# VectorE's side work dealt out one operation to a turn in an attention and feed-forward kernel on eight cores

### What does this kernel compute?

```python
x = x + attn(_layernorm(x))             # x: (4, 4096, 2048)
x = x + ffn(_layernorm(x))

def attn(x):                            # three tiers with 4, 8 and 12 heads, dk = 64
    Q, K, V = x @ W_Q, x @ W_K, x @ W_V
    K = K + low_rank(x, FK, PK); V = V + low_rank(x, FV, PV)      # tiers 0 and 1
    scores = where(causal, Qh @ Kh.T / sqrt(64), -1e30)
    return concat(softmax(scores) @ Vh) @ W_O

def ternary_quantize(w):
    scale = mean(abs(w))
    return clip(round(w / (scale + 1e-5)), -1.0, 1.0)

def ffn(x):                             # another layernorm, then
    return einsum('bsi,oi->bso', layernorm(x, gamma, beta), ternary_quantize(weight)) + bias
```

### What does the change do?

The two statistics of a half tile become two jobs, each of 512 columns (L1 has four parts), and the padding turns behind them shrink from two to one. The sum of absolute values is taken over 512 columns at a time instead of 1024, with one partial sum each, so `absacc` has 64 columns. The first ternary comparison (WL) and the second (W2) of 512 columns become jobs of their own. The next load of the staging buffer (X) follows the last job that reads the half. The first product of D6 becomes an event D6a, due one turn earlier than D6, except in the last round. The length of a use in turns is as before from use 8 on; an earlier use has eight jobs instead of seven.

```diff
--- before.py
+++ after.py
@@ -300,16 +300,16 @@
         if kind == "x":
             after = e + 4 if e == 4 else e + 1
             xs = [[("X", after, 0)], [("X", after, 1)]] if e == 4 or e >= 8 else [[], []]
-            self.jobs += [[("L1", e, 0)], [("L1", e, 1)], [("L2", e)], [], []]
+            self.jobs += [[("L1", e, i)] for i in range(4)] + [[("L2", e)], []]
             self.jobs += [[("L4", e, 0)] + xs[0], [("L4", e, 1)] + xs[1]]
             if e >= 8:
-                self.jobs += [[], [], []]
+                self.jobs += [[], []]
         elif kind == "w1":
-            self.jobs += [[("W1", e, 0), ("X", e + 1, 0)], [("W1", e, 1), ("X", e + 1, 1)], [], [], []]
+            self.jobs += [[("W1", e, 0)], [("W1", e, 1), ("X", e + 1, 0)], [("W1", e, 2)], [("W1", e, 3), ("X", e + 1, 1)], []]
         else:
             xs = [[("X", e + 1, 0)], [("X", e + 1, 1)]] if e + 1 < len(XUSES) else [[], []]
-            self.jobs += [[("W2", e, 0)], [("W2", e, 1)] + xs[0], [("W2", e, 2)], [("W2", e, 3)] + xs[1] + [("WS", e)]]
-            self.jobs += [[], [], [], []]
+            for i in range(4):
+                self.jobs += [[("WL", e, i)], [("W2", e, i)] + (xs[i // 2] if i % 2 else []) + ([("WS", e)] if i == 3 else [])]
 
     def unit_done(self, n):
         u = UNITS[n]
@@ -409,8 +409,8 @@
             self.add("X", e, 1)
         for e in range(5):
             if e < 4:
-                self.add("L1", e, 0)
-                self.add("L1", e, 1)
+                for i in range(4):
+                    self.add("L1", e, i)
                 self.add("L2", e)
             if e > 0:
                 self.add("L4", e - 1, 0)
@@ -496,6 +496,7 @@
         if k + 1 == self.step0[a + 1]:
             self.add("OC", a)
             self.add("D1", a)
+            self.at(13 if a < NA - 1 else 4, "D6a", a)
             for i, later in ((3, 7), (4, 7), (5, 10), (6, 14), (7, 14)) if a < NA - 1 else ((3, 1), (4, 1), (5, 2), (6, 4), (7, 4)):
                 self.at(later, f"D{i}", a)
 
@@ -590,7 +591,7 @@
     nr2 = place("nr2", [128, 4], F32)
     nsc = place("nsc", [128, 4], F32)
     nnm = place("nnm", [128, 4], F32)
-    absacc = place("absacc", [128, 32], F32)
+    absacc = place("absacc", [128, 64], F32)
     abs1 = place("abs1", [128, 1], F32)
     onesf = place("onesf", [128, 128], F32)
     thr = place("thr", [128, 1], F32)
@@ -1318,13 +1319,13 @@
                     t = XUSES[e[1]][1]
                     s = x_slot[e[1]]
                     q = t % 4
-                    v.wait_ge(xld[s][e[2]].sem, 16 * (x_turn[e[1]] + 1))
-                    if e[2] == 0 and t >= 4:
+                    i = e[2]
+                    if i % 2 == 0:
+                        v.wait_ge(xld[s][i // 2].sem, 16 * (x_turn[e[1]] + 1))
+                    if i == 0 and t >= 4:
                         v.wait_ge(gL2.sem, t - 3)
-                    for i in range(2 * e[2], 2 * e[2] + 2):
-                        inst = v.bn_stats(bst[:, q, 6 * i:6 * i + 6], xst[s][:, 512 * i:512 * (i + 1)])
-                    chain(inst)
-                    if e[2] == 1:
+                    chain(v.bn_stats(bst[:, q, 6 * i:6 * i + 6], xst[s][:, 512 * i:512 * (i + 1)]))
+                    if i == 3:
                         settle()
                         chain(v.bn_aggr(bmv[:, q, :], bst[:, q, :]))
                         settle()
@@ -1348,15 +1349,18 @@
                 elif kind == "W1":
                     i = XUSES[e[1]][1]
                     s = x_slot[e[1]]
-                    half = e[2]
-                    v.wait_ge(xld[s][half].sem, 16 * (x_turn[e[1]] + 1))
-                    inst = v.tensor_reduce(absacc[:, 2 * i + half:2 * i + half + 1], xst[s][:, 1024 * half:1024 * half + 1024],
+                    quarter = e[2]
+                    if quarter % 2 == 0:
+                        v.wait_ge(xld[s][quarter // 2].sem, 16 * (x_turn[e[1]] + 1))
+                    inst = v.tensor_reduce(absacc[:, 4 * i + quarter:4 * i + quarter + 1],
+                                           xst[s][:, 512 * quarter:512 * (quarter + 1)],
                                            AX.X, ALU.add, apply_absolute_value=True)
-                    _inc(inst, vW1)
-                    if i == 15 and half == 1:
+                    if quarter % 2:
+                        _inc(inst, vW1)
+                    if i == 15 and quarter == 3:
                         v.wait_ge(vW1.sem, 32)
                         _inc(v.reduce_sum(abs1[:], absacc[:], AX.X), vW1)
-                elif kind == "W2":
+                elif kind == "WL":
                     i = XUSES[e[1]][1]
                     s = x_slot[e[1]]
                     y = h_use[e[1]]
@@ -1371,6 +1375,10 @@
                         else:
                             v.wait_ge(sWS.sem, 16 * (o + 1))
                     chain(v.tensor_scalar(xh[:, y % 4, lo:lo + 512], xst[s][:, lo:lo + 512], nthr[:], None, ALU.is_lt))
+                elif kind == "W2":
+                    s = x_slot[e[1]]
+                    y = h_use[e[1]]
+                    lo = 512 * e[2]
                     settle()
                     inst = v.scalar_tensor_tensor(xh[:, y % 4, lo:lo + 512], xst[s][:, lo:lo + 512], thr[:],
                                                   xh[:, y % 4, lo:lo + 512], ALU.is_gt, ALU.subtract)
@@ -1460,12 +1468,14 @@
                     if a > 0:
                         v.wait_ge(sD4.sem, 16 * a)
                     _inc(v.reciprocal(drc[:], dsb[:]), vR)
-                elif kind == "D6":
+                elif kind == "D6a":
                     a = e[1]
                     v.wait_ge(sD5.sem, 16 * (a + 1))
                     if a >= 2:
                         v.wait_ge(sD7[a % 2].sem, 16 * (a // 2))
                     v.tensor_tensor(cc[0:64, a % 2, :], ou[0:64, 0:512], rb[0:64, 0:512], ALU.mult)
+                elif kind == "D6":
+                    a = e[1]
                     _inc(v.tensor_tensor(cc[64:128, a % 2, :], ou[0:64, 512:1024], rb[0:64, 512:1024], ALU.mult), vC)
                 elif kind == "N1":
                     t, cg = e[1:]
```

### What does the profiler show before the change?

One profiled execution on the slowest core, in us unless ns is written; L12 is line 12 of the kernel. 1 busy time (PEld: TensorE's weight loads), 2 busy tenths in 40 slices (PEclk: granted clock), 3 DMA queues, 4 the chain that ended last, 5 costly groups with the idle time before them and its releaser, 6 DMA issues.

```text
span 2785.1 us, 50152 instructions; the slowest of 8 cores (2754.1 to 2785.1 us)
## 1 busy us (share of the span) xinstructions
PE 2289.8 (82%) x11826; PEld 959.7 (34%) x11826; DVE 1705.0 (61%) x3170; ACT 1317.5 (47%) x2433; POOL 669.1 (24%) x1184
## 2 busy tenths in 40 slices
PE   2596797887788898889888879587989989998868
PEld 1253343342333344233333323122333333333323
DVE  4314575657667666877678877576676767684020
ACT  1021343433445454456554545355657576766432
POOL 3212242531221332122212212012121212121243
PEclk8798898997899899899989989688999999998979
DMA  9948374763643553343256752943425343433232
GB/s 217 159 66 141 108 168 105 150 138 92 151 99 83 122 93 81 107 103 84 69 130 167 175 145 80 209 144 96 120 84 132 92 118 100 116 108 77 91 85 89
DMA packets 279774, 326.85 MB, mean 117 GB/s; under 512 B 88192, under 2 KB 245072, under 8 KB 273360
## 3 DMA queue, kind: packets, MB, share of 16 engines
q1 hardware_dynamic: 155600, 187.40, 26.5%
q10 hardware_dynamic: 110592, 101.20, 14.6%
q0 software_dynamic: 13312, 35.03, 7.7%
HBM read 265.71 MB, written 75.89 MB: 123 GB/s over the span
## 4 chain that ended last, share of the span: by engine, by line
PE 53%; DMA 15%; DVE 11%; issue 9%; ACT 6%; POOL 5%; ACTq 1%; SPq 1%; DVEq 0%; POOLq 0%
PE o_ps L1149 12%; PE s_ps L1056 10%; PE pb L1047 8%; PE m_ps L1071 6%; PE pb L1002 5%; PE pb L1025 4%; PE pb L966 4%; DVE mpart L1431 3%; DMA rb<-d_rd 3%; DMA d_dk<-dbf 2%; DMA d_rd<-drc 2%; PE pb L983 2%; DMA xst<-x_seq 2%; POOL dbf L866 2%; POOL khat L869 2%
## 5 line engine op out<-in xcount | busy, mean ns | idle before, releaser
L1431 DVE TENSOR_REDUCE mpart<-m_ps 128x1 f32<-128x512 f32 (+1 forms) x1536 | 945.4, 652 | 389.1 <-PE m_ps L1071 383.4
L1071 PE MATMUL m_ps<-kring,qb 64*128 64x512 bf16 (+1 forms) x1728 | 560.6, 391 | 192.3 <-DVE mpart L1431 128.0
L1278 ACT ACTIVATE pt<-s_ps 128x512 bf16<-128x512 f32 (+1 forms) x672 | 396.3, 590 | 446.1 <-PE s_ps L1056 422.6
L1056 PE MATMUL s_ps<-qb,dring 64*128 64x512 bf16 (+3 forms) x1920 | 591.8, 368 | 14.7 <-ACT pt L1278 6.4
L1149 PE MATMUL o_ps<-pt,vring 128*65 128x512 bf16 (+3 forms) x1920 | 565.9, 379 | 45.7 <-POOL pt L882 23.0
L1280 ACT ACTIVATE pt<-s_ps 128x512 bf16<-128x512 f32 (+1 forms) x672 | 395.5, 589 | 85.5 <-PE s_ps L1056 82.6
L966 PE MATMUL pb<-xhat,wk_sb 128*128 128x512 bf16 x1056 | 288.8, 397 | 50.4 <-ACT kst L1219 23.0
L913 POOL TENSOR_TENSOR x<-part,x 128x512 f32<-128x512 f32 x128 | 162.8, 1273 | 538.1 <-ACT part L1248 538.1
L1047 PE MATMUL pb<-wf_sb,xnt 128*128 128x512 bf16 x1024 | 272.8, 396 | 21.8 <-ACT xnt L1255 21.8
L1002 PE MATMUL pb<-wv_sb,xhat 128*128 128x512 bf16 (+1 forms) x1344 | 285.4, 346 | 1.0 <-ACT kst L1219 1.0
L1056 PEld LDWEIGHTS s_ps<-qb,dring 64*128 64x128 bf16 x1920 | 138.8, 94 | 403.4 <-issue 382.5
(11 more groups left out here) (95 smaller groups left out, 2012.5 us busy)
## 6 DMA issues: line engine op xcount, KB each, us to landing
xst<-x_seq SPq DMA_DIRECT2D x64, 512.0 KB, 5.8
xst<-wft SPq DMA_DIRECT2D x64, 512.0 KB, 5.6
vring<-d_v ACTq DMA_DIRECT2D x240, 130.0 KB, 2.5
kring<-d_k ACTq DMA_DIRECT2D x240, 128.0 KB, 2.7
dring<-d_dk ACTq DMA_DIRECT2D x240, 128.0 KB, 3.0
x<-x_seq SPq DMA_DIRECT2D x16, 1024.0 KB, 5.6
x<-fbias POOLq DMA_DIRECT2D x16, 1024.0 KB, 9.0
out_own<-x SPq DMA_DIRECT2D x16, 1024.0 KB, 4.2
```

What stands on the lines that cost most here:

```text
L1056: return t.matmul(s_ps[:, h, q0:512], dring[64 * h:64 * h + 64, x % ND, 128 * (c % 4):128 * (c % 4) + 128], qb[64 * h:64 * h + 64, a % NQ, ...
L1071: return t.matmul(m_ps[:, h, 0:width], qb[64 * h:64 * h + 64, a % NQ, 128 * s:128 * s + 128], kring[64 * h:64 * h + 64, x % NK, 0:width], ...
L1278: _inc(a_.activation(pt[:, k % NP, 0, q0:512], s_ps[:, 0, q0:512], AF.Exp), aE)
L1431: inst = v.tensor_reduce(mpart[:, 4 * h + s, p:p + 1], m_ps[:, h, 0:plain], AX.X, ALU.max)
```

### What were the times without the change?

| | |
|---|---|
| time, median of 3 runs | 2804.87 us (2793.12 to 2917.65) |
| the profiled execution's own time | 2786.63 us |
| its span on the slowest core | 2785.1 us (cores 2754.1 to 2785.1) |
| TensorE busy (matmul) | 2289.8 us, 82% |
| VectorE busy | 1705.0 us, 61% |
| ScalarE busy | 1317.5 us, 47% |
| GpSimd busy | 669.1 us, 24% |
| chain that ended last | TensorE 53%, DMA 15%, VectorE 11%, issue 9%, ScalarE 6%, GpSimd 5% |
| mean granted TensorE clock | 0.907 to 0.914 over the cores |

### Did it help?

Run time went up by 1.2%.

The changed kernel took 2837.28 us (median of 4 runs, 2824.16 to 2914.51), against 2800.28 us for the kernel before measured beside it. The ratio is 1.0125, interval [1.0067, 1.0183]: slower by about 35 us, which is clear of the noise and less than 2%. The medians include runs with a lower clock on one die; the ratios do not.

What follows compares the result with a forecast made beforehand. The prediction took TensorE to bound the interleaved part, waiting most for VectorE's row maxima. A gain of 20 us against a loss of 15 us gave -5 us: 2800 us expected, between 2768 and 2830, with 0.93 for within 2%.

Steps and rivals of the forecast that it cites:

- What bounds the kernel: Interleaved part from about 285 us: TensorE bounds it, busy 2289.8 of 2785.1 us, and waits most for VectorE's row maxima.
- What cutting blocks is worth: VectorE side work ahead of maxima: halving about 200 blocks shortens TensorE's 76 waits, at most 52 us, counted as 20 us.
- The cost of the smaller pieces: Absolute sums on VectorE: 512-wide reductions of about 0.68 us each add 5 us of work, off the path.
- The early product's wait: First product on VectorE asks for its broadcast one turn earlier, about 1.7 us; that wait, 63.0 us before, grows by 40 us.
- VectorE's idle time takes up three quarters of all this: VectorE's 383.4 us idle before maxima takes up about three quarters of the added waits, so TensorE loses some 15 us.
- The loads' wait: Staged x and weights on VectorE: about one turn less between issue and use; waits of 34.3 and 31.3 us grow 20 together.
- The sum: Whole kernel: -20 us of gain plus 15 us lost by TensorE gives -5 us, near 2800 us, no change that counts.
- the earlier product's wait reaches TensorE: Strongest way to the other side: wait reaches TensorE whole, 82 us less 20 us gain, about 2867 us; chance of slower 0.04.

### Why was the prediction wrong?

The main cause: the first product of each round asks for the broadcast of the reciprocals one turn earlier than before. VectorE then stands 118.0 us for it instead of 69.1 on the same core, and holds back the row maxima that free TensorE's score banks. With that one event put back to its old turn, the changed kernel took 0.9967 of the time before, interval [0.9924, 1.001]; with it, 1.0125 and, measured a second time, 1.0117. With the event left early and the broadcast also issued a turn earlier it took 0.998 [0.9943, 1.0017].

- **What bounds the kernel.** The forecast said that TensorE bounds it and waits most for VectorE's maxima. That held: TensorE's waits for maxima and round ends went from 183.7 to 247.3 us on the same core (186.0 to 228.2 as a mean over the eight), and the kernel became slower, though VectorE's busy time on that core fell by 5.7 us.
- **What cutting blocks is worth.** Forecast: 20 us, at most 52 us. The runs leave this open between almost nothing and 28 us. One way: the later loads alone made the kernel before slower by 0.7%, yet the changed kernel with its product put back, which has them too, was 0.3% faster, so the rest of the change would be worth 1.0%, 28 us. The other way: the early product alone cost 0.66% and the later loads alone 0.7%, together 1.36%, against 1.25% for the whole change, which leaves some 3 us. Each of these ratios has an interval of 12 us or more to either side. The traces show no clear gain: with the product put back, TensorE's waits for maxima were 153.4 us as a mean over the eight cores against 156.2 before, and those for the end of a round 40.0 against 29.7. The longer waits for the loads may hide a gain there; no run had the cutting without the later loads.
- **The cost of the smaller pieces.** Forecast: 5 us more work in the absolute sums. They went from 38.7 to 41.9 us, 3.2 us more: two pieces of 676 ns against one of 1215 ns, 137 ns more for each block. The Trainium skill, "VectorE: DVE Perf Modes", section "The TRN2 errata", says that an operation with its source in SBUF pays a fixed cost per instruction, and gives a measured fixed term near 150 cycles for a copy at 0.96 GHz. That makes an estimate of 156 ns, and the trace agrees roughly with its 137 ns for a reduction.
- **The early product's wait: the step that failed.** Forecast: VectorE's wait for the broadcast grows by 40 us, the loads' waits by 20, VectorE's idle time takes up three quarters of all this, and product and loads together cost TensorE 15 us. The wait for the broadcast grew by 49 us, near the forecast; the share that idle time takes up was wrong. Moving the event alone cost 0.66% in the kernel before, about 18 us, for 57 us of added wait on one core, and 1.5%, about 42 us, in the changed kernel for 68 us (50.3 to 118.0 on one core). So a third to over half of the added wait came through, not a quarter. The trace of the changed kernel shows the same on VectorE: over the eight cores its waits for the broadcast and the staged loads grew by 96 us on average, its idle time ahead of the maxima, masked ones included, shrank by 46 (from 464 to 418), about half of that, and the cores took 48 us longer.
- **Why so little was taken up.** VectorE's idle time ahead of its maxima was 383.4 us in 536 pieces, 0.7 us each on average, and a single wait for the broadcast lasts 118.0 / 33 = 3.6 us. A sum of short gaps need not take up a few long waits. That is the likely reason, and one round, at 936 us of the changed kernel's trace, shows it: there VectorE stood 2.88 us for the broadcast and TensorE then idled 3.92 us.
- **The loads' wait.** Forecast: 20 us more over all staged loads, from about one turn less between issue and use. Behind the comparisons it is two turns less (five instead of seven). On the same core the growth was 37.0 us in the absolute sums, 17.0 us in the comparisons and 1.2 us in the statistics, together 55 us. Issuing the loads later, with nothing else changed, cost 0.7% [0.27%, 1.13%], about 20 us, more than the 15 us forecast for product and loads together.
- **The sum.** Forecast -20 + 15 = -5 us; measured some +35 us. Product and loads, each moved alone in the kernel before, cost 18 and 20 us, together 38 us where the forecast had 15. Counted the other way, with the product at 42 us and the loads at 20, the cutting must be worth 28 us; these three add up to the measured loss by construction, as they are differences of the same runs. The forecast's way to the other side, "the earlier product's wait reaches TensorE", had the right cause, but at full size (82 us) and with little chance; it came at half of that size or less.

What stays open: why the early product cost 1.5% in the changed kernel and 0.66% in the kernel before. The intervals nearly touch, and the difference may be measurement. The traces would fit another reading: with the product put back, the changed kernel's idle time ahead of the maxima is already down from 464 to 426 us over the eight cores, mostly filled by the loads' waits, and with the product early it shrinks by only 7 us more while the waits for the broadcast grow by 70. Nor was it tried whether the changed kernel also recovers with its loads moved back and the product left early. The granted TensorE clock went with the loss: as a mean over the cores and the runs that the ratios rest on it was 0.902 in the changed kernel, 0.904 when it was measured again, 0.910 with the product put back, 0.909 with the broadcast moved as well, and 0.908 for the kernel before measured beside them. It follows the same event, so it is no separate cause, but how much of the loss comes through it was not separated. Whether the cut of the product pair alone is worth something is open too: a run with the two products at turns 14 and 15 was at 0.995 [0.9907, 0.9993], against 0.9967 with both at 14.

### What carries over to other kernels?

When work on an in-order engine is cut into pieces and dealt out over turns, keep for every piece the distance to the transfer that it waits for: start the pieces at the old place and let the rest come later, or move the transfer ahead as well. Before such a change, read the engine's waits for DMA at the operations that move. A wait that already stands there (63.0 us here) means that the distance is used up in many rounds, and a turn taken from it comes on top: one turn of about 1.7 us (an estimate, from some 1300 turns in 2250 us) added 47 to 70 us of waiting over 48 rounds here. Weigh the length of one wait against the length of one idle gap as well as sum against sum; that this decides was argued here and not tested by itself.

### What did the runs show of the hardware?

The broadcast itself did not become slower as a rule: on the same core the broadcast, a 256 KB transfer, landed in a median of 4.1 us before and after. But the longest went from 11.9 to 17.8 us. The broadcast is also issued behind the store of the reciprocals: in the trace of the changed kernel SyncE's queue waited 116.9 us in 31 waits for that store to land ahead of the broadcast. Before the change it was nearly as long on the same core, 113.5 us in 35 waits, so it is a part of the distance that was already used up and not of what grew. After:

```profile
SPq L765 <- DVE drc L1470: 172.8, 37, 10.3
SPq L769 <- DMA d_rd<-drc: 116.9, 31, 13.9
```

In the round at 929 us of the changed kernel's trace that 4 KB store took 5.79 us of the chain and the broadcast behind it 3.75 us. The Trainium skill, "DMA: Bandwidth & Descriptors", section "Anatomy of one DMA — SWDGE (gpsimd) path", says of transfers that GpSimd issues that any semaphore wait happens on the issuing sequencer and that DMA engines do not wait themselves. These two are issued by SyncE, and the rows agree for them: the wait stands in SyncE's queue before the broadcast's issue.
